# Reordering the TensorE, VectorE and ScalarE work of a cross-attention tile in a fused decoder layer

## The diff under test

In steps 4 and later TensorE's order within a step goes from scores, queries, values, slot scores, projection, slots' turn, weighing to scores, values, slot scores, queries, slots' turn, projection, weighing (steps 2 and 3 keep the queries early but turn the slots before the projection). The second half of the weighed tokens goes to the bank of the queries (`AV`) in place of `SLOT`, except in the last tiles. VectorE computes the slots' maxima before it takes the context scores, and adds the slots' sums before the denominators. ScalarE copies `yT` and computes the slots' exponentials before the context exponentials. SyncE stores a tile's probabilities ahead of the tokens of the tile before, and the mixer's third-last chunk is turned and stored earlier.

```diff
--- before.py
+++ after.py
@@ -863,8 +863,9 @@
 
 MIXER_OVER = 7
 EARLY = 2
+SEAM = 4
 LATE_ROWS = {2: CHUNKS - 2, 3: CHUNKS - 1}
-LATE_STORES = {0: CHUNKS - 3, 3: CHUNKS - 2, 4: CHUNKS - 1}
+LATE_STORES = {3: CHUNKS - 2, 4: CHUNKS - 1}
 SLOT_WEIGHTS = (("dwv", "d_Wv"), ("dwo", "d_Wo"))
 FIRST_PIECE = 5
 PIECES = 4
@@ -972,6 +973,7 @@
             pe.wait_ge(hold["cross_in"], 3 * 16)
             pe.wait_ge(mix["proj_out"], MAIN + 1)
         wait_later(pe, s["qT_done"], t)
+        wait_later(pe, s["z_added"], 2 * (t - 6) + 2)
         for g in range(GROUPS):
             for k in range(KC):
                 last = nc.tensor.matmul(AV[:, g * P:(g + 1) * P], wq[:, k, g * P:(g + 1) * P], x1T[u][:, :, k, :],
@@ -1017,6 +1019,7 @@
     def project_last(pe):
         pe.wait_ge(s["yT_done"], TILES)
         pe.wait_ge(s["res_done"], LAST)
+        pe.wait_ge(s["z_added"], 2 * (LAST - 3) + 2)
         for j, bank in enumerate((TO, AV)):
             for k in range(KC):
                 last = nc.tensor.matmul(bank[:, 0:2 * P], yT[:, k, :], wo[:, k, 2 * j * P:2 * (j + 1) * P], start=(k == 0), stop=(k == KC - 1))
@@ -1026,7 +1029,7 @@
         return AV[:] if known(t, LAST) else SC[:, 0, :] if known(t, LAST - 1) else SLOT[:]
 
     def token_banks(t):
-        return (TO, AV) if known(t, LAST) else (TOK, SLOT)
+        return (TO, AV) if known(t, LAST) else (TOK, SLOT) if known(t, LAST - 2, LAST - 1) else (TOK, AV)
 
     def slot_scores(pe, t, u, half):
         if known(t, LAST):
@@ -1036,7 +1039,7 @@
         if known(t, LAST - 1):
             pe.wait_ge(slots["znT_done"], 1)
         elif not known(t, LAST):
-            wait_later(pe, s["z_added"], 2 * t)
+            wait_later(pe, s["sp_prT_done"], t)
         for m in range(SM):
             for k in range(KC):
                 last = nc.tensor.matmul(slot_bank(t)[:, m * P:(m + 1) * P], hold["m1"][:, k, m * P:(m + 1) * P], x2T[u][:, :, k, :],
@@ -1054,6 +1057,7 @@
         pe.wait_ge(s["sp_prT_done"], t + 1)
         if not known(t, LAST):
             pe.wait_ge(s["yT_done"], t + 3 if not known(t, LAST - 1) else TILES)
+            pe.wait_ge(s["qT_done"], t + 6 if ahead(t, 5) else TILES)
         for m in ORDER:
             if not known(t, LAST):
                 wait_later(pe, s["z_added"], 2 * t - 1 + m)
@@ -1295,6 +1299,7 @@
                     sp.dma_start(hold["o_w"][:], io["o_w"].rearrange("(k p) n -> p k n", p=P)).then_inc(hold["cross_in"], 16)
                     sp.dma_start(hold["qbias"][:], io["q_b"]).then_inc(hold["cross_in"], 16)
             load_x1T(sp, 3, 1)
+            first["store"](sp, CHUNKS - 3)
             store_probs(sp, 0)
             load_probs(sp, 0)
 
@@ -1303,11 +1308,10 @@
                     load_x1(sp, t + 2, u)
                 if ahead(t, 4):
                     load_x1T(sp, t + 4, u)
-                if before(t, 1):
-                    store_x2(sp, t - 1, 1 - u)
                 if ahead(t, 1):
                     store_probs(sp, t + 1)
                 if before(t, 1):
+                    store_x2(sp, t - 1, 1 - u)
                     store_x2T(sp, t - 1)
                 if ahead(t, 1):
                     load_probs(sp, t + 1)
@@ -1377,14 +1381,17 @@
                     return
                 if ahead(t, 2):
                     score(pe, t + 2, seq(2))
-                if ahead(t, 3):
+                if known(t, *range(SEAM)):
                     queries(pe, t + 3, 1 - u, half + 1 + u)
                 weigh_values(pe, t, seq(0))
                 if before(t, 2):
                     slot_scores(pe, t - 2, u, half - 1)
+                if ahead(t, 3) and not known(t, *range(SEAM)):
+                    queries(pe, t + 3, 1 - u, half + 1 + u)
+                if before(t, 2):
+                    turn_slots(pe, t - 2)
                 project_out(pe, t)
                 if before(t, 2):
-                    turn_slots(pe, t - 2)
                     weigh_tokens(pe, t - 2, u)
             tiles(pe, step)
             slots["output_bias"](pe, 0)
@@ -1438,20 +1445,23 @@
                     norm_factors(act, t)
                     scale_rows(act, t, u, half)
                     return
-                if ahead(t, 2) and t >= EARLY:
-                    exponents(act, t + 2)
-                if ahead(t, 3) and t < EARLY:
+                if t < EARLY:
                     take_queries(act, t + 3)
                 take_yT(act, t)
-                if ahead(t, 2) and t < EARLY:
+                if t < EARLY:
                     exponents(act, t + 2)
-                if ahead(t, 3) and t >= EARLY:
+                if EARLY <= t < SEAM:
                     take_queries(act, t + 3)
                 if t in LATE_ROWS:
                     first["normalise"](act, LATE_ROWS[t])
-                if before(t, 2):
+                if t >= 2:
                     slot_exponents(act, t - 2, u)
+                if ahead(t, 2) and t >= EARLY:
+                    exponents(act, t + 2)
+                if t >= 2:
                     take_slotsT(act, t - 2)
+                if ahead(t, 3) and t >= SEAM:
+                    take_queries(act, t + 3)
                 if t == FIRST_PIECE:
                     act.wait_ge(mix["x1_turned"], CHUNKS)
                     for w in range(2):
@@ -1506,6 +1516,7 @@
             take_scores(dve, 0, True)
             first["mask_scores"](dve, END)
             denominators(dve, 0)
+            first["turn_rows"](dve, CHUNKS - 3)
             first["rate_outputs"](dve, END)
             turn_probs(dve, 0)
             take_scores(dve, 1, False)
@@ -1517,15 +1528,18 @@
                     add_tokens(dve, t - 3, 1 - u, seq(-3))
                 if ahead(t, 1):
                     turn_probs(dve, t + 1)
-                if ahead(t, 2):
-                    take_scores(dve, t + 2, known(t, CHUNKS - 2))
+                if known(t, *range(EARLY)):
+                    take_scores(dve, t + 2, False)
                 if before(t, 1):
                     turn_x2(dve, t - 1, 1 - u)
+                if before(t, 2):
+                    slot_maxima(dve, t - 2, seq(-2))
+                if ahead(t, 2) and not known(t, *range(EARLY)):
+                    take_scores(dve, t + 2, known(t, CHUNKS - 2))
+                if before(t, 2):
+                    slot_sums(dve, t - 2, u, seq(-2))
                 if ahead(t, 2):
                     denominators(dve, t + 2)
-                if before(t, 2):
-                    slot_maxima(dve, t - 2, seq(-2))
-                    slot_sums(dve, t - 2, u, seq(-2))
                 if known(t, LAST - 1):
                     slots["invert_sums"](dve, 0)
                     for m in range(SM):
```

## The computation

```python
x = _layernorm(x + mixer(x, ...))            # Mamba-2-like mixer, 2 x 2048 tokens of 512
x = _layernorm(x + _L0_xattn_ref(x, ctx))    # causal cross attention, 16 heads, 77 context rows
x = _layernorm(x + _L0_ffn_ref(x))           # 16 slots read all tokens, 16 experts, tokens read the slots

# _L0_xattn_ref
q = (x @ q_w + q_b).reshape(B, T, H, D).transpose(0, 2, 1, 3)
att = softmax(where(causal, einsum('bhtd,bhsd->bhts', q, k) / sqrt(D), -inf))
y = einsum('bhts,bhsd->bhtd', att, v).transpose(0, 2, 1, 3).reshape(B, T, C)
return y @ o_w + o_b

# _L0_ffn_ref, the first of its steps: the slots attend to all tokens
o = q + _mha(q, x, x, d_Wq, d_bq, d_Wk, d_bk, d_Wv, d_bv, d_Wo, d_bo)   # q: 16 slots, 16 heads
```

## Where the time went without the edit

| what | value |
|---|---|
| time, median of 3 runs | 1521.76 us (1517.11 to 1521.77) |
| profiled execution: time / span | 1513.52 us / 1511.8 us |
| TensorE busy, whole span | 1315.2 us (87%) |
| VectorE busy, whole span | 788.5 us (52%) |
| 520 to 640 us: TensorE / VectorE / ScalarE / GpSimd busy | 107.04 / 102.47 / 45.50 / 28.28 us of 120 |
| granted TensorE clock there | 1.00 of full speed |
| DMA share / bytes there | 0.77 / 225 GB/s |
| store of a tile's probabilities, issue to landing (median) | 3.3 us |
| load of turned queries' input, issue to landing (median) | 5.3 us |

### Its profile

The page is one execution under the profiler, slowest core; times in us unless marked ns, Lnnn a source line. Parts: engine busy times, 40 slices in busy tenths (PEclk is TensorE's granted clock), DMA queues, the critical chain, the costliest instruction groups (busy, mean ns, idle before and its releaser), DMA issues.

```text
span 1511.8 us, 25784 instructions
## 1 busy us (share of the span) xinstructions
PE 1315.2 (87%) x10085; PEld 768.2 (51%) x10085; DVE 788.5 (52%) x1450; ACT 442.9 (29%) x1158; POOL 219.1 (14%) x182
## 2 busy tenths in 40 slices
PE   7899999999989898988989888886766776679998
PEld 4777777777756565656666555221111111126554
DVE  1656567666787888888888863100000000004665
ACT  2434444444235333333333331000000000002444
POOL 1122221022131212122222210000000000001221
PEclk9999999999999999999999999988887778889999
DMA  9453344344467887767777778999999999995673
GB/s 339 162 148 94 82 119 117 86 119 116 116 188 217 243 260 210 221 192 227 202 222 207 206 240 309 416 419 423 428 427 424 427 427 427 423 423 178 200 235 125
DMA packets 133925, 379.71 MB, mean 251 GB/s; under 512 B 15739, under 2 KB 53243, under 8 KB 116680
## 3 DMA queue, kind: packets, MB, share of 16 engines
q1 hardware_dynamic: 129032, 363.77, 69.5%
q10 hardware_dynamic: 4800, 14.68, 2.6%
HBM read 311.03 MB, written 67.37 MB: 250 GB/s over the span
## 4 chain that ended last, share of the span: by engine, by line
PE 45%; DMA 23%; DVE 19%; ACT 5%; issue 3%; SPq 0%; POOL 0%; DVEq 0%; ACTq 0%; POOLq 0%
DMA all_ring<-in_e_Wg 21%; PE mxw_bank L184 10%; PE mix_scores L730 7%; PE mix_scores L1714 4%; PE mxw_bank L2198 4%; PE mxw_bank L1060 4%; DVE all_space L1169 4%; DVE all_more L1154 3%; DVE all_space L1140 3%; DVE all_more L1138 3%; DVE all_more L1145 3%; ACT all_space L1081 2%; PE mix_scores L2231 2%; PE mxw_bank L2231 2%; PE mix_scores L1737 2%
## 5 line engine op out<-in xcount | busy, mean ns | idle before, releaser
L1714 PE MATMUL mix_scores<-all_ring,all_space 128*32 128x512 f32 x968 | 148.0, 706 | 80.0 <-DMA all_ring<-in_e_Wg 42.8
L1764 DVE TENSOR_TENSOR all_space<-all_space 128x512 f32<-128x512 f32 x16 | 11.1, 694 | 377.6 <-ACT all_space L1773 377.6
L184 PE MATMUL mxw_bank<-all_ring,all_space 128*128 128x256 f32 x768 | 176.9, 384 | 1.6 <-DMA all_space<-in_WinT 1.6
L184 PEld LDWEIGHTS mxw_bank<-all_ring,all_space 128*128 128x128 f32 x768 | 143.4, 190 | 32.3 <-issue 10.8
L1773 ACT ACTIVATE all_space<-mix_scores 128x512 f32<-128x512 f32 x32 | 19.1, 597 | 406.6 <-PE mix_scores L1723 406.6
L254 DVE SCALAR_TENSOR_TENSOR all_ring<-all_ring,all_space 128x256 f32<-128x256 f32 x192 | 84.4, 482 | 75.0 <-ACT all_ring L203 72.7
L1714 PEld LDWEIGHTS mix_scores<-all_ring,all_space 128*32 128x32 f32 x968 | 31.0, 118 | 179.8 <-DMA all_ring<-in_e_Wg 71.6
L1737 PE MATMUL mix_scores<-all_ring,all_space 128*32 128x512 f32 x480 | 113.2, 745 | 10.2 <-DVE all_space L1767 10.2
L1014 PE MATMUL mxw_bank<-all_space 128*128 128x512 f32 x248 | 113.8, 602 | 6.3 <-ACT all_space L1126 6.3
L1233 POOL TENSOR_TENSOR all_space<-all_space,all_more 128x1232 f32<-128x1232 f32 x32 | 72.5, 2267 | 290.4 <-DVE all_more L1148 290.4
L730 PE MATMUL mix_scores<-all_space,all_ring 128*128 128x512 f32 x240 | 105.4, 592 | 0.0
(11 more groups left out here) (312 smaller groups left out, 2092.2 us busy)
## 6 DMA issues: line engine op xcount, KB each, us to landing
all_ring<-in_e_W SPq DMA_DIRECT2D x55, 2048.0 KB, 24.8
all_ring<-in_e_Wg SPq DMA_DIRECT2D x28, 2048.0 KB, 26.2
scratch_probs<-all_more SPq DMA_DIRECT2D x32, 768.0 KB, 3.3
all_space<-scratch_probs SPq DMA_DIRECT2D x64, 256.0 KB
all_ring<-in_xT SPq DMA_DIRECT2D x8, 1024.0 KB, 9.3
all_ring<-scratch_rates SPq DMA_DIRECT2D x64, 128.0 KB, 4.6
all_z<-in_x SPq DMA_DIRECT2D x16, 512.0 KB, 5.3
scratch_x1T<-all_more SPq DMA_DIRECT2D x128, 64.0 KB, 1.8
```

Source lines behind the costliest of these rows:

```text
L184: last = nc.tensor.matmul(bank[:, i * BT:(i + 1) * BT], hold["win"][:, k, m * P:(m + 1) * P], hold["xT"][b % 2][:, k, :], start=(k == 0), ...
L1714: last = nc.tensor.matmul(bank[w][q * ROWS:(q + 1) * ROWS, :], hm[u][:, k, :], weights[k % 2][:, q * FQ:(q + 1) * FQ], start=(k == 0), sto ...
```

## On the chip

The kernel now needs 2.6% less time.

| what | before | after |
|---|---|---|
| time, median | 1520.58 us (1517.11 to 1521.77, 4 runs) | 1480.29 us (1473.08 to 1487.18, 4 runs) |
| profiled execution: time / span | 1513.52 / 1511.8 us | 1476.99 / 1475.3 us |
| 520 to 640 us: TensorE / VectorE busy of 120 us | 107.04 / 102.47 us | 115.10 / 94.69 us |
| same stretch: DMA share / bytes | 0.77 / 225 GB/s | 0.83 / 247 GB/s |
| weighing of the tokens starts in steps 4 / 28 | 495.63 / 865.12 us | 494.47 / 827.78 us |

The ratio is 0.9738, with a 95% interval of 0.9684 to 0.9792: 2.6% faster. A second set of five runs gave 0.9752 (0.9730 to 0.9774). The last two lines of the table locate the gain: 1.2 us of it are there by step 4, 37.3 us by step 28, 37.5 us at the end of the stage, and 36.5 us in the span. It arises in the steady steps of the cross stage, and what lies behind keeps all but 1.0 us of it.

What follows compares the result with a forecast made beforehand. The prediction took TensorE to bound the cross stage once its waits were covered: 25 steps times 1.35 us are 34 us, so 1521.8 - 34 = 1488 us, between 1477 and 1503 in 8 cases of 10.

Steps and rivals of the forecast that it cites:

- 34 were predicted: Steady cross stage: 25 steps (4 to 28), each 1.35 us shorter, save 34 us.
- The cause: Cross stage: queries and projection cover TensorE's waits for the slots' exponentials and turned slots' copy, 1.08 and 0.47 us a step.
- what frees 1.9 us: VectorE in the cross stage: the slots' maxima leave the overlap with GpSimd, freeing about 1.9 us per step.
- The feared slower way: Residual stalled 1.9 us beside GpSimd, values wait for their bank: step about 15.6 us, time about 1531 us; slower 0.07.
- the adding that it read as running beside GpSimd's bias addition: VectorE's operations reading one operand from PSUM kept their 0.8 us apiece beside GpSimd, so the moved ones should too.
- Two terms: Cross-stage step: 15.24 - 1.08 - 0.47 = 13.7 us, and 0.2 us a step left for the earlier values.
- 0.2 us a step were left: Allowance in each cross step for the earlier values, which need VectorE to free their bank and the probabilities to land.
- the 2 us that were left for them: Steps 2, 3 and the last ones of the cross stage add or take about 2 us.

Runs made afterwards that it cites:

- the kernel with all four edits: Changed kernel with new order from step 2, expert pieces early in ScalarE's step, tokens stored before probabilities, slot weights in steps 20 to 23: 1473.79 us, 0.9694.

## Review

### Why the prediction was right

The prediction was 1488 us within 1477 to 1503; 1480.29 us was measured, 2.6% below the kernel before, in the lower part of the range. By medians the gain is 40.3 us, by the two profiled executions 36.5; 34 were predicted. The account below is that of the profiled ones.

**The cause held.** In the cross stage TensorE stood still in each step for the slots' exponentials (1.08 us) and for the copy of the turned slots (0.47 us). The main cause of the gain is that other TensorE work now stands in both places: the queries between slot scores and turn, the projection between turn and weighing, with VectorE and ScalarE serving the slots first. A step fell from 15.24 to 13.00 us where nothing else holds it. With the projection put back ahead of the turn the kernel took 1504.5 us, with the queries put back to the start of the step 1568.3 us, against 1480, and in both a wait ahead of the turn or the weighing came back. These two runs give the direction and not the price of each place: 1.71 and 0.96 us of wait ahead of the weighing in them were for the copy of the queries, which must leave the bank that the change lets the weighing share. Neither was run with the bank of before.

**It needs both sides.** The prediction treated VectorE's order as what frees 1.9 us and TensorE's as what hides the waits. Neither works alone: VectorE's and ScalarE's new order with TensorE's old one took 1563.6 us, as VectorE waited 3.3 to 7.5 us a step for the slot scores; TensorE's new order with theirs of before took 1663.9 us, as TensorE waited 5.2 to 6.8 us a step for exponentials. VectorE's saving is real (the operation on 128x2 fell from 2.05 to 0.16 us in the changed kernel and with VectorE's and ScalarE's new order alone) and was not by itself what bounded.

**The feared slower way did not come.** The residual and the adding of tokens might have been stalled beside GpSimd; the residual takes 0.69 us, starting together with GpSimd's 2.27 us normalisation, and the adding of tokens behind it 1.38 us for both halves, against 1.60 before. Both read one operand from PSUM, whereas the stalled operation had both of its tensor inputs in SBUF. The prediction had less to go by than it says: the adding that it read as running beside GpSimd's bias addition overlapped it by 0.32 us only (652.31 to 652.63 us). The Trainium skill, "SBUF — State Buffer", section "SBUF: two separate sides", says that a VectorE operation with two SBUF inputs and a GpSimd operation that reads SBUF exclude each other for a whole instruction; this case's traces agree, with 2.05 us against 0.16 us for the first kind and an unchanged 0.69 us for the other.

**Two terms were mis-sized, and cancelled by luck.** The step was to be 15.24 - 1.08 - 0.47 = 13.69 us; it is 13.00 to 13.2. The missing 0.69 us lies in blocks that follow each other more closely. From the start of the projection to that of the next block 3.44 us pass and not 4.67 - 1.08 = 3.59, for the turn 0.22 and not 0.92 - 0.47 = 0.45, for the queries 3.57 and not 3.77, for the weighing 1.81 and not 1.91. Subtracting the idle time alone leaves this out. Against that, 0.2 us a step were left for the bank and the loads, and the runs showed about 0.8: between the weighings of steps 4 and 28 lie 333.3 us, 13.89 a step. The prediction's 13.69 + 0.2 comes to the same 13.89, which is luck; a second profile of the same kernel has 329.8 us, 13.74 a step. The steps of before average 369.5 / 24 = 15.40 us and not 15.24, which makes 36.2 us for the 24 steps, where 34 were predicted for 25; the first and last steps add 1.3 us, within the 2 us that were left for them, and 1.0 us is lost behind the stage.

**What the 0.8 us are.** They sit in seven steps of 14.0 to 19.7 us. Four of these wait for the probabilities' load, two for the turned tile, one for the copy of the queries. The values stand 1 us into the step now and not 4.8 us, so their load is needed earlier; the DMA engines are 82% busy; and a wait of 4.55 us was followed by half the granted clock, with which the values took 1.93 us and not 1.08. Two steps, 5 and 9, make 13 of the 19 us. Cutting the expert weights fetched in this stage to an eighth of their bytes removed the waits of the later steps (1474.7 us), but not those of steps 5 to 9. With the slot weights fetched in steps 20 to 23 in place of 5 to 8, the expert pieces moved within the step and two further edits, steps 6 to 9 fell to 52.8 us (55.1 to 60.1 in eight other profiles with the new order) and steps 21 to 24 rose to 59.4 us (52.5 to 55.7), and the kernel took 1473.8 us. The Trainium skill, "DMA: Bandwidth & Descriptors", section "Issuing engines are not separate DMA queues", says that transfers issued by different engines interleave on the same 16 DMA engines; these runs agree: with ScalarE's pieces alone moved within the step, SyncE's store of the probabilities took 4.3 us to land, against 3.8 us. In the kernel with all four edits, of which one also changed that store's place in SyncE's queue, it took 5.5 us.

**Parts of the change that carry nothing.** With the weighed tokens back in the bank of before the kernel took 1481.0 us, with the store of a tile's tokens back ahead of that of the probabilities 1475.6 us, beside 1479.7 us for the changed kernel in the same set. That the new order starts only in step 4 costs: started in step 2, the kernel took 1475.0 us, 0.9700 of the time before (0.9678 to 0.9722) beside 0.9752 (0.9730 to 0.9774). Steps 2 and 3 of the changed kernel still put the queries first and wait 3.1 us each for the exponentials; in step 3 the queries also wait 1.81 us for the bank that they now share with the weighed tokens.

**Open.** An earlier start of the new order and expert pieces fetched earlier in the step, each worth about 5 us by the medians, do not add up; waits that move between steps were seen, and not separated by further runs. What the mixer's late stores contribute to the wait of step 5 was not tried alone. This wait, 2.9 to 5.0 us, was there in each of the nine profiles with the new order of all engines, and absent where the projection stood ahead of the turn. How much of the gain each of the two places carries, without the shared bank, is open too.

### What to carry to other kernels

When a busy engine waits at the end of a chain through other engines, list what else it does in the step and put it between the request and the use, and reorder the other engines in the same edit: here either half alone lost 3 to 9% and both together gained 2.6%. Price a removed wait by the distance between the starts of the operations around it and not by the idle time alone, and check what is now needed earlier: a load needed 3.8 us earlier in the step became the new wait. Read the places of scattered waits from more than one profile.

### What the runs showed of the hardware

- A VectorE operation on 128x2 with both inputs in SBUF took 2.05 us, ending within 0.01 us of GpSimd's 2.27 us normalisation, and 0.16 us away from it; one of 128x512 with an input in PSUM took 0.69 us in both places.
- A short wait can cost more than itself, and its length alone does not decide. After waits of 2.89, 4.55 and 6.78 us TensorE ran at a granted clock of 0.50, the lower of its two levels (1.2 GHz), and the same blocks took 1.94 and 1.93 us for 1.08 and 6.32 us for 3.60; after one of 1.81 us, too, the queries took 5.44 us for 3.73. But after waits of 3.14 us (changed kernel, 477 us) and 2.44 us (the kernel with lighter expert pieces, 567 us) the clock stayed at 1.00 and the blocks behind took their 3.60 and 1.08 us. The Trainium skill, "TensorE: Matmul & The Clock Gate", section "What's actually happening", says that the clock takes only these two levels according to how busy the engine has been; the windows inside these stretches show 0.50, and values between only where the change falls inside a window (0.79 from 718 to 720 us in the kernel with VectorE's old order).
- One more VectorE operation in a step shows at once: step 14, in which the causal mask adds one of 1.44 us, takes 14.39 us beside 13.1 in the changed kernel, through a wait for the copy of the queries that frees the bank; with the bank of before, where nothing waits for that copy, this step took 13.15 us. So the shared bank does cost in single steps (1.2 us here), though not in the whole kernel's time.
